# Thirteen matrix products whose result nobody reads, added to each attention iteration

## The chip, the cores and the metric

The program runs on one core of a Trainium2 chip. That core has a matrix engine (TensorE, PE in the profile; PEld is its loading of weights), a vector engine (VectorE, DVE), a scalar engine (ScalarE, ACT), a general engine (GpSimd, POOL) and the queue that issues DMAs (SyncE, SP). Each engine takes its instructions strictly in the order in which the program lists them, and the engines wait for each other through semaphores. TensorE writes its results into PSUM, here one tile `ps` of eight banks of 128 x 512 numbers each; VectorE and ScalarE read them there. The metric is the device time of one execution in microseconds (us), the median of several runs. TensorE's clock is granted by the chip at one of two levels, 1.2 or 2.4 GHz; the profile prints it as a share, 0.5 or 1.0.

## The reference

The network has six sublayers on an input `x` of 16 sequences, 512 tokens and 128 features. The change lies in the phase that computes the first three of them and the entry of the fourth:

```python
x = L0_attn_q
x = x + 0.5 * _L0_ffn_ref(_layernorm(x), theta, phi, ...)     # first small network
x = x + _L0_attn_ref(_layernorm(x), Wq, Wk, Wv, Wo)           # attention, 16 heads
x = x + 0.5 * _L0_ffn_ref(_layernorm(x), theta, phi, ...)     # the same small network again
...                                                           # two expert layers and a state-space mixer

def _L0_ffn_ref(x, theta, phi, theta_noise, phi_noise):
    real = einsum(x, cos(theta + theta_noise)); imag = einsum(x, sin(phi + phi_noise))
    return sqrt(real * real + imag * imag)

def _L0_attn_ref(q, Wq, Wk, Wv, Wo):
    xq, xk, xv = rope(q @ Wq), rope(q @ Wk), q @ Wv
    ...
    scores = softmax(xq @ xk * scale)
    return (scores @ xv) @ Wo
```

## The kernel before

The program has three phases, one after the other: `attention_phase`, a mixer phase and a last expert phase. The change touches the first alone.

`attention_phase` runs a software pipeline of 19 iterations (`ITERATIONS = BATCH + 3`), with three sequences in flight. Iteration `i` normalises and runs the small network on sequence `i` (the "new" half, slots of `x8` 0 to 3) and on sequence `i - 3` (the "old" half), projects queries and keys of sequence `i`, computes row maxima for sequence `i - 1`, and the exponentials, the sums with the values and the denominators of sequence `i - 2`. Attention proper runs in iterations 2 to 17 (`is_att`), the new half in 0 to 15, the old half from 3 on, so iterations 3 to 15 are alike and do everything.

An iteration has 64 slots `q`, each with one tile of attention. Every engine has its own loop over the same 64 slots, and a table, `ATTENTION_AT`, says in which slot each further step stands; that is an order written out by hand, not a scheduler's. In each slot TensorE computes one tile of scores (`shifted_scores`, L708) into bank 0 or 1, and one tile of scores for a maximum (`scores`, L724) into bank 2 or 3. ScalarE turns the first into numerators (`exponentials`, L506), VectorE reduces the second (`maximum`, L347). L708 of slot n waits for the exponential of slot n - 2, and L724 for the reduction of two tiles before, so that TensorE can never be more than two slots ahead of either. Every four slots follow the sum with the values (`values`, L746), and every eight the denominators (`denominators`, L755), which wait for sums that GpSimd makes (`add_pair`, L579).

Banks 4 and 5 are shared by all the rest. In the order of the slots: the values' projection (slots 0, 1, 7, 8; bank 5, copied out by ScalarE at L519, semaphore `v`), the attention's output (slot 4), the first transposes of the normalised tokens (`transposes`, L634, slot 16), the small network's products (slots 18 and 22; L650), which ScalarE squares (L478, semaphore `sq`), the second transposes (slot 36), and the projections of queries and keys (L665, slots 37 to 60). Between the squares and the second transposes ScalarE takes the square root (slot 25, L543, with an ACT_TABLE_LOAD before and after it), VectorE adds the residual (L320) and computes mean and variance (slots 25 to 29, L304 and L310 to L313), GpSimd forms the reciprocal deviations (L563, L566), and ScalarE normalises (`normalise`, L468, slots 31 to 34, and slots 11 to 14 for the first normalisation). Between slot 8 and slot 16, and between slot 22 and slot 36, nothing is written to bank 5 other than by the steps named.

Of the kernel before, what the change touches and what calls it, by code (L numbers as in the profile page):

```python
# [22 lines left out]
P = 128  # L23
BATCH, SEQ, D = 16, 512, 128
NT = SEQ // P
# [36 lines left out]
def count_choices(v, dve, sem, mark, gif, onehot, w, cnt_acc):  # L62
# [12 lines left out]
    "ffn": 18, "squares": 19, "ffn_b": 22, "squares_b": 22, "sqrt": 25, "resid": 25, "stats2": 27, "aggr2": 29,  # L75
    "xn2": 31, "turn2": 36, "evac2": 35, "gate": 37, "gate_in": 37, "next_hi": 50, "next_lo": 55, "gate_top": 41, "gate_count": 45,
    "project": (37, 38, 39, 40, 41, 42, 45, 46, 47, 49, 50, 51, 53, 56, 59, 60), "high_lag": 3, "low_lag": 2,
    "denominators_lag": 3, "maxima": 5,
}

HEAD_GROUPS = 6
# [2 lines left out]
def attention_phase(nc, ins, x3_out, n3_out, w, cnt_acc, later):  # L84
# [4 lines left out]
    with ExitStack() as ctx:  # L89
        def sb(name, shape, dt=F32):  # L90
            return ctx.enter_context(nc.sbuf_tensor(name, shape, dt))
# [15 lines left out]
        sq = sb("sq", [P, 2, 2, 2, D])  # L107
# [23 lines left out]
        ps = ctx.enter_context(nc.psum_tensor("ps", [P, 8, 512], F32))  # L131
# [6 lines left out]
        S = {n: ctx.enter_context(nc.semaphore("a_" + n)) for n in names}  # L138
# [17 lines left out]
        AT = ATTENTION_AT  # L156
# [17 lines left out]
        def is_new(i):  # L174
            return i < BATCH

        def is_att(i):
            return 2 <= i <= BATCH + 1

        def is_old(i):  # L180
            return 3 <= i
# [4 lines left out]
        def tiles(i):  # L186
            return [NT * h + t for h in halves(i) for t in range(NT)]
# [5 lines left out]
        def ffns_before(i):  # L193
            return sum(len(tiles(k)) // 2 for k in range(i))

        def maximum_at(i, q):

            m = SLOTS * (i - 1) + q - LAG
            return m if 0 <= m < BATCH * SLOTS else None

        def guard_at(i, q):
            m = SLOTS * (i - 1) + q - LAG
            half = SLOTS // 2
            return m // half - 1 if 0 < m <= BATCH * SLOTS and m % half == 0 else None
# [8 lines left out]
        with nc.Block(no_gpsimd_drain=True) as block:  # L213
# [406 lines left out]
            def _(pe):  # L620
                mm = nc.tensor.matmul
# [46 lines left out]
                def project_values(b, t):  # L668
                    if t:
                        pe.wait_ge(S["v"], NT * b + t)  # L670
                    else:
                        pe.wait_ge(S["pair_free"], 4 * NG * min(b + 2, BATCH))
                    xt = [x[:, b % 2, P * t:P * t + P] for x in (xnh, xnl)]
                    three_passes(ps[:, 5, :], xt, [w["wv"][:, c, :] for c in range(2)]).then_inc(S["v_ps"], 1)
# [23 lines left out]
                def shifted_scores(b, s, g):  # L698
                    j, kt = s // NT, s % NT
                    n = SLOTS * b + NG * s + g  # L700
                    if n == 0:
                        pe.wait_ge(S["ones"], HEAD_GROUPS)
                    if n >= 2:
                        pe.wait_ge(S["exp"], n - 1)
                    if s % (HEADS // 2) == 0 and g == 0:
                        pe.wait_ge(S["mrow_sent", 2 * s // HEADS], 16 * (b + 1))
                    h = NG * ring(b, j) + g
                    mm(ps[:, g % 2, :], kst[:, h, P * kt:P * kt + P], qst[:, h, :],  # L708
                       start=True, stop=True).then_inc(S["st"], 1)
# [6 lines left out]
                def scores(m):  # L716
                    b, s, t = m // SLOTS, m % SLOTS // NT, m % NT
                    j, g = s // NG, s % NG
                    if g == 0 and t == 0:
                        pe.wait_ge(S["stacked", ring(b, j)], stacked(b, j))  # L720
                    n = job_of["tile", m]
                    bank_read(n)
                    h = NG * ring(b, j) + g
                    mm(ps[:, 2 + n % 2, :], qst[0:3 * DH, h, P * t:P * t + P], kst[0:3 * DH, h, :],  # L724
                       start=True, stop=True).then_inc(S["s"], 1)

                def guard_row(k):
                    n = job_of["guard", k]
                    pe.wait_ge(S["s_read"], SLOTS // 2 * (k + 1))
                    bank_read(n)  # L730
                    h = HEADS // 2 * (k % 2)
                    for t in range(NT):
                        ins = nc.tensor.transpose(ps[0:HEADS // 2, 2 + n % 2, P * t:P * t + P],
                                                  mS[:, k // 2 % 2, t, h:h + HEADS // 2], w["ident"][:, :])
                    ins.then_inc(S["s"], 1)

                def values(b, s):
                    j, kt = s // NT, s % NT
                    pe.wait_ge(S["exp"], SLOTS * b + NG * (s + 1))
                    if s < NT:  # L740
                        pe.wait_ge(S["v"], NT * b + kt + 1)
                    if kt == 0 and NG * b + j:
                        pe.wait_ge(S["o"], NG * b + j)
                    for g in range(NG):
                        h = NG * g + j
                        ins = mm(ps[DH * g:DH * g + DH, 6, :], vt[:, kt, DH * h:DH * h + DH], pr[:, s % 2, g, :],  # L746
                                 start=kt == 0, stop=kt == NT - 1, skip_group_check=True)
                    ins.then_inc(S["pv"], 1)

                def denominators(b, n):  # L750
                    pe.wait_ge(S["prs"], NG * ((HEADS // 2 - 2) * b + n + 1))
                    if n % 2 == 0 and NG * b + n:
                        pe.wait_ge(S["den"], NG * b + n // 2)
                    for g in range(NG):
                        ins = mm(ps[DH * g:DH * g + DH, 7, :], w["ones"][:, 0:DH], prs[:, g, :],  # L755
                                 start=n % 2 == 0, stop=n % 2 == 1, skip_group_check=True)
                    ins.then_inc(S["dn"], 1)

                def denominators_directly(b, s):
                    kt = s % NT  # L760
                    if kt == 0:
                        pe.wait_ge(S["den"], NG * b + NG - 1)
                    for g in range(NG):
                        ins = mm(ps[DH * g:DH * g + DH, 7, :], w["ones"][:, 0:DH], pr[:, s % 2, g, :],
                                 start=kt == 0, stop=kt == NT - 1, skip_group_check=True)
                    ins.then_inc(S["dd"], 1)

                pe.wait_ge(S["ident_in"], 16)
                for i in range(ITERATIONS):
                    for q in range(SLOTS):  # L770
                        s, t = q // NT, q % NT
                        if is_att(i):
                            shifted_scores(i - 2, s, t)
                        if maximum_at(i, q) is not None:
                            scores(maximum_at(i, q))
                        if guard_at(i, q) is not None:
                            guard_row(guard_at(i, q))
                        if is_att(i) and s and t == 1:
                            values(i - 2, s - 1)
                        n, lag = q // (2 * NT), q % (2 * NT)  # L780
                        if is_att(i) and 0 < n < HEADS // 2 - 1 and lag == AT["denominators_lag"]:
                            denominators(i - 2, n - 1)
                        if is_att(i) and s > HEADS - NT and t == 3:
                            denominators_directly(i - 2, s - 1)
                        if is_att(i) and q in AT["values"]:
                            project_values(i - 2, AT["values"].index(q))
                        if is_old(i) and q == AT["output"]:
                            output(i - 3)
                        if q == AT["turn1"]:
                            transposes(i, 1)  # L790
                        if q == AT["ffn"]:
                            for k in range(2):
                                ffn(i, k)
                        if q == AT["ffn_b"]:
                            for k in range(2, len(tiles(i)) // 2):
                                ffn(i, k)
                        if q == AT["turn2"]:
                            transposes(i, 2)
                        if is_old(i) and q == AT["gate"]:
                            gate(i)  # L800
                        if is_new(i) and q in AT["project"]:
                            project(i, AT["project"].index(q) // 2, AT["project"].index(q) % 2)
                    if is_att(i):
                        values(i - 2, NG * NT - 1)
                        denominators_directly(i - 2, HEADS - 1)
# [1190 lines left out]
```

## Time and profile before

| what | value |
|---|---|
| median of three runs | 2530.32 us (2524.23 to 2531.66) |
| span of the profiled execution, first to last instruction | 2524.8 us |
| TensorE busy | 2163.5 us, 86% of the span |
| VectorE busy | 1827.8 us, 72% |
| ScalarE busy | 1410.7 us, 56% |
| GpSimd busy | 1455.5 us, 58% |

The page gives no time of the profiled execution other than its span, which lies inside the range of the three runs, 5.5 us below their median. TensorE has the largest share, but a share over the span mixes stages that have different limits. The rows that the argument needs are those of the iterations: how long each takes, which clock was granted in it, what TensorE does in the slots concerned, and what it waits for. A row of the timeline merges like instructions that follow each other; the text in brackets is the idle time of the engine just before the row, and what ended it.

### The profile page before, as it was taken

What the parts mean: (1) busy time and instruction counts of PE and PEld (TensorE: products, weight loads), DVE (VectorE), ACT (ScalarE), POOL (GpSimd) and SP (SyncE); (2) the same over time, 40 slices, a digit from 0 to 9 for tenths busy, and PEclk for the clock granted to TensorE, in tenths of its full rate; (3) what the DMA queues carried; (4) which work ended last, traced back from release to release, by engine and by line L of the source; (5) the groups of instructions that cost most, each with busy time, mean ns of one, the idle gap of its engine ahead of it and who ended that gap; (6) DMA issues with size and microseconds to landing.
All of it is one profiled execution on the core that took longest, in us unless ns stands there. A gap on an engine that the chain in (4) does not pass through costs nothing. (4 is left out here: it accounts for less than half of the span.)

```text
span 2524.8 us, 39953 instructions
## 1 busy us (share of the span) xinstructions
PE 2163.5 (86%) x14226; PEld 994.3 (39%) x14226; DVE 1827.8 (72%) x4240; ACT 1410.7 (56%) x2651; POOL 1455.5 (58%) x1264
## 2 busy tenths in 40 slices
PE   3689989989889889989989998569898899898878
PEld 1223333333323333323323322236566566665534
DVE  5777777777777777777777773358888888887668
ACT  2166566566566566566566566254555655556234
POOL 3366666665665665665665645146555656565358
PEclk9799999999999999999999999689999999999789
DMA  3221211112112112112112120100000000000033
GB/s 116 55 49 38 50 36 46 47 35 51 42 34 51 43 34 56 38 34 58 35 34 59 31 69 9 30 13 22 26 22 26 26 22 26 22 18 14 14 100 109
DMA packets 86598, 103.70 MB, mean 41 GB/s; under 512 B 10240, under 2 KB 68736, under 8 KB 86272
## 3 DMA queue, kind: packets, MB, share of 16 engines
q1 hardware_dynamic: 86400, 101.16, 15.3%
q8 instruction: 113, 1.85, 0.3%
q14 instruction: 85, 0.70, 0.1%
HBM read 29.55 MB, written 20.97 MB: 20 GB/s over the span
## 5 line engine op out<-in xcount | busy, mean ns | idle before, releaser
L347 DVE TENSOR_REDUCE mS<-ps 128x1 f32<-128x512 f32 x1024 | 676.9, 681 | 301.8 <-PE ps L724 297.3
L506 ACT ACTIVATE pr<-ps 128x512 f32<-128x512 f32 x1024 | 585.9, 597 | 383.7 <-PE ps L708 365.6
L579 POOL TENSOR_TENSOR prs<-pr 128x512 f32<-128x512 f32 x384 | 487.3, 1288 | 243.3 <-ACT pr L506 243.3
L708 PE MATMUL ps<-qst,kst 97*128 97x512 f16 x1024 | 397.2, 391 | 53.3 <-ACT pr L506 52.2
L724 PE MATMUL ps<-kst,qst 96*128 96x512 f16 x1024 | 400.4, 392 | 36.6 <-DVE mS L347 25.7
L746 PE MATMUL ps<-pr,vt 128*32 128x512 f32 x2048 | 279.6, 619 | 0.0
L708 PEld LDWEIGHTS ps<-qst,kst 97*128 97x128 f16 x1024 | 99.1, 98 | 419.3 <-ACT pr L506 307.3
L583 POOL TENSOR_TENSOR terms<-terms 128x512 f32<-128x512 f32 x128 | 162.4, 1268 | 69.3 <-DVE terms L340 69.3
L340 DVE TENSOR_TENSOR terms<-ps,shared 128x512 f32<-128x512 f32 x256 | 173.1, 678 | 34.9 <-POOL lo L588 29.7
L588 POOL TENSOR_TENSOR lo<-terms,hi 128x512 f16<-128x512 f32 x128 | 148.0, 1156 | 76.9 <-ACT hi L486 76.9
L724 PEld LDWEIGHTS ps<-kst,qst 96*128 96x128 f16 x1024 | 101.1, 99 | 150.4 <-DVE mS L347 80.1
L486 ACT CAST hi<-terms 128x512 f16<-128x512 f32 x128 | 78.8, 616 | 114.0 <-POOL terms L583 114.0
L755 PE MATMUL ps<-prs,ones 128*32 128x512 f32 x768 | 108.2, 637 | 33.9 <-POOL prs L579 33.9
L1394 ACT ACTIVATE m_sqy<-m_yzT 128x256 f32<-128x256 f32 x64 | 26.6, 415 | 179.3 <-DVE m_yzT L1205 179.2
L665 PE MATMUL ps<-xnh,wq 128*128 128x512 f16 x256 | 98.9, 390 | 31.3 <-DVE terms L340 22.4
L1491 POOL TENSOR_TENSOR m_own<-m_own 128x256 f32<-128x256 f32 x64 | 78.1, 1221 | 78.9 <-ACT m_own L1372 78.9
L1164 DVE TENSOR_TENSOR m_xv<-m_xr,m_coef 128x1536 f32<-128x1536 f32 x64 | 118.5, 1854 | 0.0
L1533 PE MATMUL m_ps<-m_xe,ew_hl 128*128 128x512 f16 x384 | 105.3, 395 | 9.8 <-DVE ew_hl L1240 4.2
L1486 POOL TENSOR_TENSOR m_rl<-m_rl 128x512 f32<-128x512 f32 x32 | 60.3, 1886 | 91.5 <-ACT m_rl L1398 91.5
L563 POOL TENSOR_TENSOR rstd<-veps,minus_half 128x8 f32<-128x8 f32 (+1 forms) x38 | 55.1, 1450 | 96.2 <-DVE veps L313 96.2
L665 PE MATMUL ps<-xnh,wk 128*128 128x512 f16 x256 | 97.2, 382 | 12.4 <-DVE terms L340 12.4
L571 POOL TENSOR_TENSOR xn<-sq 128x256 f32<-128x256 f32 x64 | 46.7, 749 | 100.4 <-ACT sq L478 100.3
(267 smaller groups left out, 4399.2 us busy)
## 6 DMA issues: line engine op xcount, KB each, us to landing
qst<-hi SPq DMA_DIRECT2D x128, 128.0 KB, 2.4
kst<-hi SPq DMA_DIRECT2D x128, 128.0 KB, 2.4
qst<-lo SPq DMA_DIRECT2D x64, 128.0 KB, 2.4
kst<-lo SPq DMA_DIRECT2D x64, 128.0 KB, 2.4
x<-in_q SPq DMA_DIRECT2D x16, 256.0 KB, 2.8
shared<-in_rope SPq DMA_DIRECT2D x1, 4096.0 KB, 14.4
x<-yold SPq DMA_DIRECT2D x16, 256.0 KB, 2.5
n<-kept SPq DMA_DIRECT2D x16, 256.0 KB, 2.1
```

The lines of the kernel that those rows point to most:

```text
L340: v.tensor_tensor(terms[:, p % 2, c, :], ps[:, 4 + c, :], w["rope"][:, 2 * kq + c, g, :], ALU.mult).then_inc(S["pair_free"], 1)
L347: v.tensor_reduce(mS[:, b % 2, t, s:s + 1], ps[:, 2 + n % 2, :], AX, ALU.max).then_inc(S["s_read"], 1)
L506: a.activation(pr[:, s % 2, g, :], ps[:, g % 2, :], ACT.Exp, scale=ATT_SCALE).then_inc(S["exp"], 1)
L579: g.tensor_tensor(prs[:, c, :], pr[:, 0, c, :], pr[:, 1, c, :], ALU.add).then_inc(S["prs"], 1)
L583: g.tensor_tensor(terms[:, p % 2, 0, :], terms[:, p % 2, 0, :], terms[:, p % 2, 1, :], ALU.add).then_inc(S["rot"], 1)
L588: g.tensor_tensor(lo[:, p // NG, p % NG, :], terms[:, p % 2, 0, :], hi[:, p // NG, p % NG, :], ALU.subtract).then_inc(S["lo"], 1)
L665: ins = mm(out, lhs[a], rhs[b], start=k == 0, stop=k == 2)
L708: mm(ps[:, g % 2, :], kst[:, h, P * kt:P * kt + P], qst[:, h, :], start=True, stop=True).then_inc(S["st"], 1)
L724: mm(ps[:, 2 + n % 2, :], qst[0:3 * DH, h, P * t:P * t + P], kst[0:3 * DH, h, :], start=True, stop=True).then_inc(S["s"], 1)
L746: ins = mm(ps[DH * g:DH * g + DH, 6, :], vt[:, kt, DH * h:DH * h + DH], pr[:, s % 2, g, :], start=kt == 0, stop=kt == NT - 1, skip_group_c ...
L755: ins = mm(ps[DH * g:DH * g + DH, 7, :], w["ones"][:, 0:DH], prs[:, g, :], start=n % 2 == 0, stop=n % 2 == 1, skip_group_check=True)
L1164: v.tensor_tensor(xv[:, t % 2].rearrange("p c h r q -> p c h (r q)"), xr[:, b % 2, t].rearrange("p (o h) r q -> p o h (r q)", o=1).to_broa ...
```

## The change

In 5 of the 64 slots of each attention iteration (iterations 2 to 17), ahead of that slot's other TensorE instructions, matrix products are issued: 2 in slot 14, 3 in slot 27, 2 in slot 31, 3 in slot 32, 3 in slot 33. Each multiplies a 128 x 128 piece of `wv` with the whole 128 x 512 of it (fp16, the form of the projections' products) into all of bank 5. Nothing reads that result: the transposes of slot 16 and of slot 36 overwrite it. The products of slot 14 stand behind a wait for the copies of the values (`v`), the others behind a wait for the squares of the iteration (`sq`), which are the last readers of bank 5 ahead of them. No other instruction is added, removed or moved.

```diff
-    "denominators_lag": 3, "maxima": 5,
+    "denominators_lag": 3, "maxima": 5, "unread": {14: 2, 27: 3, 31: 2, 32: 3, 33: 3},
...
+                def unread(i, n, lap):
+
+                    if lap == 1:
+                        pe.wait_ge(S["v"], NT * (i - 1))
+                    else:
+                        pe.wait_ge(S["sq"], ffns_before(i + 1))
+                    for _ in range(n):
+                        mm(ps[:, 5, :], w["wv"][:, 0, 0:P], w["wv"][:, 0, :], start=True, stop=True)
+
                 pe.wait_ge(S["ident_in"], 16)
                 for i in range(ITERATIONS):
                     for q in range(SLOTS):
                         s, t = q // NT, q % NT
+                        if is_att(i) and q in AT["unread"]:
+                            unread(i, AT["unread"][q], 1 if q < AT["turn1"] else 2)
                         if is_att(i):
                             shifted_scores(i - 2, s, t)
```

TensorE in iteration 4, slots 31 to 33 and the sum with the values behind them, before the change (L708 and L724 are a slot's two tiles of scores):

```order
L708 MATMUL ps<-qst,kst 128x512 [waits a_exp]
L724 MATMUL ps<-kst,qst 128x512 [waits a_s_read]
L708 MATMUL ps<-qst,kst 128x512 [waits a_mrow_sent1,a_exp]
L724 MATMUL ps<-kst,qst 128x512 [waits a_s_read]
L708 MATMUL ps<-qst,kst 128x512 [waits a_exp]
L724 MATMUL ps<-kst,qst 128x512 [waits a_s_read]
L746 MATMUL ps<-pr,vt 32x512 [waits a_exp]
```

The same engine and slots in the changed program, up to the last slot's scores (L775 is the line of the added products):

```order
L775 MATMUL ps<-wv 128x512 [waits a_sq]
L775 MATMUL ps<-wv 128x512
L708 MATMUL ps<-qst,kst 128x512 [waits a_exp]
L724 MATMUL ps<-kst,qst 128x512 [waits a_s_read]
L775 MATMUL ps<-wv 128x512 [waits a_sq]
L775 MATMUL ps<-wv 128x512 x2
L708 MATMUL ps<-qst,kst 128x512 [waits a_mrow_sent1,a_exp]
L724 MATMUL ps<-kst,qst 128x512 [waits a_s_read]
L775 MATMUL ps<-wv 128x512 [waits a_sq]
L775 MATMUL ps<-wv 128x512 x2
L708 MATMUL ps<-qst,kst 128x512 [waits a_exp]
L724 MATMUL ps<-kst,qst 128x512 [waits a_s_read]
```

Eight products now stand ahead of the scores of these three slots; the order of what was there is unchanged.

TensorE in slot 27 of the same iteration, with the denominators (L755) that end it, before:

```order
L708 MATMUL ps<-qst,kst 128x512 [waits a_exp]
L724 MATMUL ps<-kst,qst 128x512 [waits a_s_read]
L755 MATMUL ps<-prs,ones 32x512 [waits a_den,a_prs]
L755 MATMUL ps<-prs,ones 32x512 x3
L708 MATMUL ps<-qst,kst 128x512 [waits a_exp]
```

And in the changed program:

```order
L775 MATMUL ps<-wv 128x512 [waits a_sq]
L775 MATMUL ps<-wv 128x512 x2
L708 MATMUL ps<-qst,kst 128x512 [waits a_exp]
L724 MATMUL ps<-kst,qst 128x512 [waits a_s_read]
L755 MATMUL ps<-prs,ones 32x512 [waits a_den,a_prs]
L755 MATMUL ps<-prs,ones 32x512 x3
L708 MATMUL ps<-qst,kst 128x512 [waits a_exp]
```

Three products stand ahead of the slot's scores, and so ahead of the denominators, which wait for GpSimd.

## Rows read from the trace of the kernel before

**Rows 1.** The page: span, and granted clock in 40 slices (tenths)
```profile
span 2524.8 us, 39953 instructions
...
PEclk9799999999999999999999999689999999999789
```

**Rows 2.** Windows, one per iteration: length, busy by engine, granted clock, DMA
```profile
222.96:317.79 94.83, 86.23 (x478) 30.93 (x476) 68.93 (x155) 58.85 (x109) 58.52 (x50) 0.96 0.18 43
317.79:410.92 93.13, 83.03 (x477) 29.82 (x476) 68.75 (x155) 58.75 (x110) 58.52 (x50) 1.00 0.18 43
410.92:505.66 94.74, 86.12 (x477) 30.84 (x476) 68.80 (x155) 58.86 (x109) 58.52 (x50) 0.96 0.18 43
...
693.55:786.68 93.13, 84.47 (x477) 30.08 (x476) 68.82 (x155) 58.90 (x109) 58.53 (x50) 0.98 0.18 43
...
sum 1222.61, PE 1100.79 PEld 393.17 DVE 895.07 ACT 764.43 POOL 760.76; mean PE 84.68 PEld 30.24 DVE 68.85 ACT 58.80 POOL 58.52
```

**Rows 3.** Windows around slot 35, of iteration 4 and of iteration 5
```profile
354.50:358.00 3.50, 1.61 (x9) 0.38 (x12) 1.39 (x2) 3.50 (x9) 3.05 (x3) 1.00 0.25 57
...
447.70:451.10 3.40, 1.70 (x12) 0.38 (x12) 1.36 (x2) 3.40 (x9) 2.99 (x3) 1.00 0.68 157
451.10:454.60 3.50, 3.50 (x18) 1.83 (x11) 0.72 (x2) 1.60 (x4) 0.00 (x0) 0.51 0.00 0
```

**Rows 4.** Timeline of TensorE, iteration 4, slots 27 to 35: start, length, instruction
```profile
344.31 0.38 PE L708 MATMUL ps<-qst,kst 97*128 97x512 f16 x1
...
347.74 0.39 PE L708 MATMUL ps<-qst,kst 97*128 97x512 f16 x1 [1.04 <-ACT pr L506]
...
350.21 0.38 PE L708 MATMUL ps<-qst,kst 97*128 97x512 f16 x1
351.10 0.39 PE L724 MATMUL ps<-kst,qst 96*128 96x512 f16 x1 [0.51 <-DVE mS L347]
...
352.52 0.39 PE L724 MATMUL ps<-kst,qst 96*128 96x512 f16 x1 [0.81 <-DVE mS L347]
...
353.12 0.39 PE L724 MATMUL ps<-kst,qst 96*128 96x512 f16 x1
353.44 1.07 PE L746 MATMUL ps<-pr,vt 128*32 128x512 f32 x8
355.41 0.39 PE L708 MATMUL ps<-qst,kst 97*128 97x512 f16 x1 [0.91 <-ACT pr L506]
```

**Rows 5.** Timeline of ScalarE, iteration 4: last squares, first normalisation of slot 31
```profile
341.18 0.60 ACT L478 ACTIVATE sq<-ps 128x512 f32<-128x512 f32 x1 [0.27 <-PE ps L650]
...
353.99 0.88 ACT L468 ACTIVATE xn<-ynew,shift,rstd 128x128 f32<-128x128 f32 x2 [2.72 <-POOL shift L566]
```

**Rows 6.** Timeline of TensorE: projections at the full clock, scores at half of it
```profile
363.53 0.38 PE L665 MATMUL ps<-xnl,wq 128*128 128x512 f16 x1
363.75 0.38 PE L665 MATMUL ps<-xnh,wq 128*128 128x512 f16 x1
...
452.30 0.61 PE L708 MATMUL ps<-qst,kst 97*128 97x512 f16 x1
452.70 0.63 PE L724 MATMUL ps<-kst,qst 96*128 96x512 f16 x1
```

**Rows 7.** Timeline of TensorE, iteration 4, slot 16
```profile
329.69 0.39 PE L708 MATMUL ps<-qst,kst 97*128 97x512 f16 x1 [0.64 <-ACT pr L506]
```

**Rows 8.** Timeline of VectorE, iteration 4: maxima of slots 30 to 34
```profile
351.77 2.48 DVE L347 TENSOR_REDUCE mS<-ps 128x1 f32<-128x512 f32 x4
356.05 0.69 DVE L347 TENSOR_REDUCE mS<-ps 128x1 f32<-128x512 f32 x1 [1.80 <-PE ps L724]
```

**Rows 9.** Timeline of TensorE, iteration 16, slots 27 and 28
```profile
1470.78 1.06 PE L755 MATMUL ps<-prs,ones 128*32 128x512 f32 x8
1471.95 0.39 PE L708 MATMUL ps<-qst,kst 97*128 97x512 f16 x1
```

**Rows 10.** Window of iteration 17, slots 27 to 35
```profile
1546.80:1557.00 10.20, 9.49 (x36) 1.28 (x32) 1.89 (x11) 7.14 (x14) 6.12 (x6) 0.50 0.09 27
```

## The prediction, made before the changed kernel ran

> **What bounds the kernel now.** I read the page first, for the clock: most slices of the granted clock print 9 or more, so TensorE runs at 2.4 GHz nearly everywhere, but a 9 can hide short falls [rows 1]. Next I cut the attention phase into windows of one iteration each, 13 of them alike [rows 2]. They take one of two lengths: 93.13 us in six, some 94.7 us or a little more in seven. TensorE's instruction count hardly differs, 477 or 478; what differs is the granted clock. The two that keep 1.00 take 93.13 us. Of the eight at 0.98, with one fall, four take 93.13 and four about 94.7, and the three at 0.96, with more, are long. So it matters where a fall lies.
>
> Zooming in shows the two places. One is slot 28, the other slots 35 and 36. In iteration 5 TensorE works 1.70 us of the 3.40 us before 451.1; then 3.50 us follow in which it is busy throughout at 0.51, its 1.2 GHz level [rows 3]. Iteration 4 has as sparse a stretch, 1.61 of 3.50 us, and the clock stays at 1.00 behind it [rows 3]. So the sparse stretch is needed for a fall, and does not decide alone. TensorE is sparse there because it waits in short pieces for the exponentials and the maxima, 0.5 to 1.0 us each [rows 4]; ScalarE itself had waited 2.72 us for the deviations to come through VectorE and GpSimd [rows 5]. The chain that sets an iteration in slots 25 to 34 is square root, residual, statistics, deviations, normalisation; TensorE has room in it. From slot 36 on TensorE has no such room (3.50 busy of 3.50 in the fall [rows 3]), and a half clock there costs time. A fall in slot 28 is caught up before ScalarE gets its deviations, and costs nothing.
>
> **What the falls cost.** Thirteen windows sum to 1222.61 us; thirteen at 93.13 would be 1210.69 [rows 2]. The difference, **11.9 us**, is all that a steady clock can give back in these iterations.
>
> **What the change adds.** Thirteen products in 16 iterations are 208. Their form is that of the projections, which follow each other at 0.22 us (363.53 to 363.75); the scores of slot 36 in iteration 5, at half the clock, stand 0.40 us apart [rows 6]. So an iteration gets 13 x 0.22 = 2.9 us of TensorE work, 46 us in all, and twice that at the low level. What matters is how much lies beside other work:
>
> - Slot 14, two products, 0.43 us: TensorE then waits 0.64 us for an exponential in slot 16 [rows 7]. Cost nothing, 0.43 us if that cover were gone.
> - Slot 27, three, 0.65 us: its L708 goes from 344.31 to 344.96, and the L708 of slot 28 waits for its exponential until 347.74 anyway, 1.04 us of it idle [rows 4]. Nothing.
> - Slot 31, two: L708 goes from 350.21 to 350.64, and L724 still waits for the reduction that ended its wait at 351.10 [rows 4]. Its exponential comes 0.4 us later, which ScalarE covers with its 2.72 us of waiting [rows 5].
> - Slot 32, three: L708 from 351.32 (0.22 behind 351.10) to 351.97; L724 waits until 352.52 as before [rows 4]. Nothing.
> - Slot 33, three: L708 from 352.74 to 353.39, L724 from 353.12 to 353.61, the sum with the values (L746), 0.32 behind it, from 353.44 to 353.93, done at 355.0. L708 of slot 34 waits for an exponential until 355.41 [rows 4]. VectorE's last maximum of the row at 351.77 ends some 0.5 us later, inside the 1.80 us that it idles before 356.05 [rows 8]. Nothing.
>
> The added waits are for `v` and for `sq`. What is queued behind each is the slot's L708 and L724, and so both ScalarE and VectorE. The last squares end at 341.78, 2.5 us before slot 27 [rows 4, 5], so `sq` does not hold; `v` is complete once ScalarE's copy of slot 8 is done, and TensorE is at most two slots ahead of ScalarE. Cost of the waits: nothing, for the length of an issue the trace has no separate row. No DMA and no other queue is moved.
>
> The iterations with one half alone are tighter. In iteration 16 (iteration 2 is its like) slot 28's L708 starts at 1471.95, 0.11 us after the denominators end at 1471.84 [rows 9]: 0.65 us of products there can push it by up to 0.54. I take 0.5 for each of the two, 1.0 together, between 0 and 1.1. In iteration 17 the clock is at 0.50 for 10.2 us and TensorE is busy 9.49 of them [rows 10]; eight products at 0.40 are 3.2 us, less the 0.71 idle, 2.5 us, if the low clock stays, and a small gain if the products keep it up. I take 0.5, between -1 and 2.5.
>
> **Sum.** Gain 11.9, cost 1.5: **10.4 us less**. The profiled execution has a span of 2524.8 [rows 1] and would come to 2514.4. The median of the runs stands 5.5 us above it, which no row explains; later phases have falls of their own (the slices with 6 to 8 [rows 1]) that this change does not address. I carry the difference over: 2530.3 - 10.4 = **2519.9, forecast 2520**.
>
> **Does it do what it says?** The weak step is that the eight products in slots 31 to 33 end at 353.4, more than 4 us before 358.0, the point that answers in iteration 4 to the 451.1 of iteration 5, one length of 93.13 earlier [rows 2, 3]. The sparse stretch keeps its own few instructions; only L746 slides 0.49 us into it, 0.49 on top of 1.61 [rows 3, 4]. In slot 28 the products stand at the fall, but a fall there was free. I think the added work is enough in most positions: the stretch with 1.61 passed once even without it, and now what stands before it is denser and its first part busier.
>
> The row and the rule part here. TensorE never idles longer than 1.04 us in one piece in these slots [rows 4], and the clock fell [rows 3]. The Trainium skill, "TensorE: Matmul & The Clock Gate", section "Why this matters for your kernels", tells one to avoid long idle gaps between bursts of matmuls; by that alone these slots would never have lost the clock, the products would be mere load, and the time would be that of rival two. The trace does not bear it out.
>
> **Rivals.**
> 1. *Part of the falls stay.* Half of the seven long iterations remain: gain 6.0, cost 1.5, **2526**. For it: slots 34 and 35 get no product. Against: L746 slides in.
> 2. *The falls stay as they are*, or others take their place: no gain, cost 1.5, **2532**. For it: the likeness of the stretches in iterations 4 and 5, which shows that position decides. Against: eight products are 1.7 us in a region where TensorE was idle for 2.2 us (0.51, 0.81, 0.91 [rows 4]).
> 3. *Slower: the products of slots 31 to 33 come onto the chain.* L724 behind them feeds VectorE's four maxima, which run without a gap from 351.77 to 354.25 [rows 8]; if these were what the iteration waits for, 8 x 0.22 = 1.7 us in each of 16 iterations are 28 us, less 11.9: **+16, 2546**. It decides from 0.74 us exposed per iteration (11.9 / 16). Against: the deviations leave VectorE before 351.77, and every engine has a wait behind these slots.
>
> **How the numbers follow.** Forecast 0.55, rival one 0.22, rival two 0.12, rival three 0.11. The median of three runs varies too: the runs of before span 7.4 us, and 0.3% (7.6 us) is about what a measurement of this kernel can tell from no change. Faster by more than that means below 2522.7: four in five of the forecast's outcomes and a third of rival one's, **0.52**; slower above 2537.9: **0.11**; the rest, **0.37**, within. The forecast's own range is 2513 to 2525. For 8 in 10 I go from the fastest run with the whole gain, 2524.2 - 11.9 = 2512, to rival two, 2532.
>
> **What would show it.** Right: the thirteen like windows all at 1.00 and 93.13 us; L708 of slots 28 and 34 starting where they did, relative to the iteration; no wait before L775. Half right: windows of 94.7 with 0.98 that remain, with the low clock at slot 36. Wrong: windows above 93.13 at clock 1.00 (products on the chain), or L775 at 0.40 spacing, which means that they run at the low clock and are pure load. Wrong as well would be a gain in the iterations that the mixer or the last phase takes back, by falls at other points of their rows.

## The result, and the profile after

The changed kernel took a median of 2520.7 us (2518.35 to 2524.12, six runs) beside 2530.2 of the kernel before on the same chip: ratio 0.9966, interval 0.9954 to 0.9977. So it is 9.5 us faster by the medians. The profiled execution took 2522.25 us, 1.85 of it outside its span.

The page of the changed kernel, span and granted clock in 40 slices, which answers to [rows 1]:

```profile
span 2520.4 us, 40369 instructions
...
PEclk8799999999999999999999999689999999999789
```

The span is 4.4 us shorter, less than the medians, and the clock line looks as it did: the falls inside an iteration are too short for its slices. The instructions are 416 more, 208 products with one weight load each. One window per iteration (length, busy by engine with counts, granted clock, DMA share, GB/s; iterations 4, 7 and 8, and the sum of 3 to 15) answers to [rows 2]:

```profile
314.80:407.92 93.12, 85.52 (x490) 31.13 (x489) 68.83 (x155) 58.84 (x109) 58.53 (x50) 1.00 0.18 43
...
594.21:688.96 94.75, 87.15 (x490) 32.00 (x489) 68.84 (x155) 58.84 (x109) 58.56 (x50) 0.98 0.18 43
688.96:782.10 93.14, 85.54 (x490) 31.12 (x489) 68.85 (x155) 58.84 (x110) 58.55 (x50) 1.00 0.18 43
...
sum 1215.68, PE 1116.82 PEld 406.74 DVE 894.96 ACT 764.92 POOL 761.14; mean PE 85.91 PEld 31.29 DVE 68.84 ACT 58.84 POOL 58.55
```

Ten of the thirteen like iterations have 93.12 to 93.17 us at clock 1.00 with 13 products more, and three (7, 9 and 11) have 94.75 to 94.77 with one fall each; before, seven were long. The sum gives 1222.61 - 1215.68 = 6.9 us back, where 11.9 were to be had. All falls at slot 28 are gone, and part of those at slot 35 is left. Two windows of iteration 7 show such a fall, as [rows 3] did for iteration 5 before:

```profile
631.10:634.50 3.40, 2.00 (x15) 0.38 (x12) 1.42 (x3) 3.40 (x9) 2.87 (x3) 1.00 0.34 78
634.50:637.90 3.40, 3.40 (x18) 1.93 (x11) 0.69 (x1) 1.48 (x4) 0.00 (x0) 0.50 0.02 5
```

TensorE works 2.00 us of the 3.40 ahead of the fall (1.70 before), and then the whole of 3.40 at half the clock. The timeline of TensorE in iteration 4, slots 14, 16 and 27 to 34, answers to [rows 4] and [rows 7] (start, length, instruction; in brackets the idle time just before and what ended it):

```profile
324.85 0.61 PE L775 MATMUL ps<-wv 128*128 128x512 f16 x2
...
326.69 0.39 PE L708 MATMUL ps<-qst,kst 97*128 97x512 f16 x1 [0.36 <-ACT pr L506]
...
341.31 0.81 PE L775 MATMUL ps<-wv 128*128 128x512 f16 x3
341.96 0.38 PE L708 MATMUL ps<-qst,kst 97*128 97x512 f16 x1
...
344.74 0.39 PE L708 MATMUL ps<-qst,kst 97*128 97x512 f16 x1 [1.02 <-ACT pr L506]
...
347.21 0.60 PE L775 MATMUL ps<-wv 128*128 128x512 f16 x2
...
349.75 0.81 PE L775 MATMUL ps<-wv 128*128 128x512 f16 x3
350.40 0.38 PE L708 MATMUL ps<-qst,kst 97*128 97x512 f16 x1
350.62 0.38 PE L724 MATMUL ps<-kst,qst 96*128 96x512 f16 x1
350.93 1.07 PE L746 MATMUL ps<-pr,vt 128*32 128x512 f32 x8
352.41 0.39 PE L708 MATMUL ps<-qst,kst 97*128 97x512 f16 x1 [0.42 <-ACT pr L506]
```

This iteration starts 3.00 us earlier than before (306.07 instead of 309.07). With that taken off, L708 of slot 16 stands where it did [rows 7], L708 of slot 27 is 0.65 later and that of slot 28 is not; L708 of slot 33 is 0.66 later, L746 0.49 later, and L708 of slot 34 is not: its idle time has gone from 0.91 to 0.42. No row of L775 has a wait.

The gain of 6.9 is not all that moved. From before to after, in this pair of executions: first row of iteration 2, 0.4 us earlier; iterations 3 to 15, 6.9 less; iterations 2, 16 and 17, 1.0 less; the stretch from the start of the mixer to its first products, 3.4 more; the rest 0.5 more; in sum 4.4 less. The mixer's stretch, which the change does not touch, in a window of the changed kernel:

```profile
1615.55:1696.38 80.83, 56.41 (x307) 30.35 (x308) 36.97 (x79) 36.03 (x65) 27.00 (x23) 0.76 0.05 14
```

The kernel before took 77.46 us there, with the same counts within one, at clock 0.81; the profiles of the twelve experiments below have 76.6 to 77.7.

### The profile page after: what moved, and what is told of

Read it like the earlier page. It is cut to its first block and busy times, and to the rows that moved or that the text cites. A ratio compares the mean times of both kernels' runs of the same rounds, so it can differ in the third digit from the quotient of the medians.

```text
span 2520.4 us, 40369 instructions
## 1 busy us (share of the span) xinstructions
PE 2188.4 (87%) x14434; PEld 1016.3 (40%) x14434; DVE 1827.5 (73%) x4240; ACT 1411.2 (56%) x2651; POOL 1455.9 (58%) x1264
## 5 line engine op out<-in xcount | busy, mean ns | idle before, releaser
L708 PE MATMUL ps<-qst,kst 97*128 97x512 f16 x1024 | 391.4, 385 | 44.1 <-ACT pr L506 43.4
L724 PE MATMUL ps<-kst,qst 96*128 96x512 f16 x1024 | 395.5, 387 | 28.2 <-DVE mS L347 16.5
L746 PE MATMUL ps<-pr,vt 128*32 128x512 f32 x2048 | 273.3, 606 | 0.0
L708 PEld LDWEIGHTS ps<-qst,kst 97*128 97x128 f16 x1024 | 98.7, 97 | 381.2 <-ACT pr L506 271.6
L724 PEld LDWEIGHTS ps<-kst,qst 96*128 96x128 f16 x1024 | 100.7, 98 | 140.4 <-DVE mS L347 63.8
L755 PE MATMUL ps<-prs,ones 128*32 128x512 f32 x768 | 104.2, 615 | 24.5 <-POOL prs L579 23.2
```

## The experiments

All start from the changed kernel. There were three sets of four, in the order of the numbers: e1 to e4, e5 to e8, e9 to e12. The ratios are to the kernel before on the same chip (medians 2527.3, 2527.7 and 2526.7 us). "Long" counts, among the thirteen like windows, those lengthened to between 94.6 and 95.4 by a fall at slots 33 to 37; falls at slot 28 alone leave a window at 93.1. Counts and sums are those of one profiled execution. The iterations' windows, here and in [rows 2], start 8.7 us into the iteration.

| kernel | products | median us | ratio, interval | falls at slot 28 | long | sum of 13 |
|---|---|---|---|---|---|---|
| before | none | 2526.7 to 2530.2 | 1 | 6 | 7 | 1222.61 |
| changed | 14, 27, 31 to 33 | 2520.7 | 0.9966 [0.9954, 0.9977] | 0 | 3 | 1215.68 |
| e5, the same | 14, 27, 31 to 33 | 2521.7 | 0.9976 [0.9966, 0.9985] | 0 | 5 | 1218.89 |
| e1 | the same, 8 columns each | 2527.3 | 1.0003 [0.9991, 1.0014] | 6 | 7 | 1222.09 |
| e8 | 27 | 2526.8 | 0.9996 [0.9987, 1.0006] | 0 | 7 | 1222.00 |
| e7 | as changed, iterations 3 to 15 alone | 2523.1 | 0.9981 [0.9970, 0.9992] | 0 | 4 | 1217.24 |
| e9 | 27, 31 to 33 | 2523.1 | 0.9985 [0.9975, 0.9995] | 0 | 4 | 1217.45 |
| e2 | 31 to 33 | 2515.0 | 0.9950 [0.9934, 0.9965] | 3 | 1 | 1213.17 |
| e11, the same | 31 to 33 | 2517.3 | 0.9969 [0.9956, 0.9983] | 3 | 1 | 1212.23 |
| e10 | 14, 31 to 33 | 2519.7 | 0.9975 [0.9966, 0.9985] | 3 | 0 | 1210.94 |
| e3 | 27, 32 to 35 | 2517.3 | 0.9964 [0.9951, 0.9978] | 0 | 0 | 1211.03 |
| e6, the same | 27, 32 to 35 | 2515.1 | 0.9950 [0.9933, 0.9966] | 0 | 0 | 1211.02 |
| e12 | 32 to 35 | 2513.8 | 0.9958 [0.9940, 0.9976] | 3 | 0 | 1210.56 |
| e4 | 14, 27, three times those of 31 to 33 | 2538.5, one run | none | 0 | 0 | 1226.57 |

**e1: is it the work or the order?** The products keep their places, waits and number, but write 8 columns instead of 512.

```diff
-                        mm(ps[:, 5, :], w["wv"][:, 0, 0:P], w["wv"][:, 0, :], start=True, stop=True)
+                        mm(ps[:, 5, 0:8], w["wv"][:, 0, 0:P], w["wv"][:, 0, 0:8], start=True, stop=True)
```

> The same 13 products stand in the same slots behind the same waits, but each streams 8 columns instead of 512. Theory (the work itself keeps TensorE's clock up): the falls come back, about seven of the thirteen like iterations take some 94.7 us again, and the time is that of the kernel before, 2528 to 2533. Rival (the order, the waits or the later start of the scores behind the products do it): windows as in the changed kernel, 93.13 us in ten or more of thirteen, time 2518 to 2523.

Measured: 2527.3 us, 0.7 below the range, but that of the kernel before on the same chip: no gain. Windows of iterations 3 and 4, and the sum:

```profile
222.59:317.36 94.77, 86.29 (x490) 31.46 (x489) 68.87 (x155) 58.87 (x110) 58.59 (x50) 0.96 0.18 43
317.36:410.52 93.16, 83.23 (x490) 30.39 (x489) 68.77 (x155) 58.75 (x110) 58.58 (x50) 1.00 0.18 43
...
sum 1222.09, PE 1102.80 PEld 400.98 DVE 894.45 ACT 764.51 POOL 761.45; mean PE 84.83 PEld 30.84 DVE 68.80 ACT 58.81 POOL 58.57
```

490 matmuls as in the changed kernel, and yet seven long windows and six falls at slot 28, as before. The waits and the issues are free within the interval, and what recovers the time is the 512 columns of the products. This run does not tell their work from the later start that it gives the scores behind them (0.65 us in slot 27, 0.08 here); e3 does.

**e2 and e11: the eight products of slots 31 to 33 alone.**

```diff
-    "denominators_lag": 3, "maxima": 5, "unread": {14: 2, 27: 3, 31: 2, 32: 3, 33: 3},
+    "denominators_lag": 3, "maxima": 5, "unread": {31: 2, 32: 3, 33: 3},
```

> Only the eight products of slots 31 to 33; those of slots 14 and 27 are gone. Theory (a fall in slot 28 is free, and the gain is that of slot 35): falls at slot 28 return in some iterations at 93.13 us, falls at slot 35 stay at 0 to 4 of thirteen, time as the changed kernel, 2517 to 2524. Rival (the products of slot 27 carry part of the gain, because a fall there disturbs what follows): more than four iterations at 94.7, time 2524 to 2530.

Measured: 2515.0 us, 2.0 below the range and the lowest median of its set, with five products fewer. The windows of iterations 5, 10 and 15:

```profile
411.42:504.56 93.14, 85.72 (x485) 30.82 (x484) 69.12 (x155) 58.96 (x110) 58.54 (x50) 0.98 0.18 43
...
877.12:971.03 93.91, 84.78 (x485) 30.54 (x484) 69.60 (x155) 58.84 (x109) 58.57 (x50) 1.00 0.18 43
...
1343.56:1438.33 94.77, 86.24 (x485) 31.21 (x484) 68.84 (x155) 58.84 (x110) 58.53 (x50) 0.98 0.17 40
```

Iteration 5 has a fall, at slot 28, and 93.14 us. Iteration 15 has the one fall at slot 35 that is left, and is long. (Iteration 10, at 93.91 and clock 1.00, is another thing: VectorE is busy 0.77 us more there with as many instructions.) The timeline of TensorE in iteration 5, which starts at 402.7, with its fall at slot 28:

```profile
441.37 0.48 PE L708 MATMUL ps<-qst,kst 97*128 97x512 f16 x1 [1.03 <-ACT pr L506]
...
443.05 1.93 PE L746 MATMUL ps<-pr,vt 128*32 128x512 f32 x8
...
448.50 1.07 PE L746 MATMUL ps<-pr,vt 128*32 128x512 f32 x8
449.50 0.39 PE L708 MATMUL ps<-qst,kst 97*128 97x512 f16 x1
```

The same place of iteration 10, which starts at 868.4 and has no fall:

```profile
913.25 1.06 PE L746 MATMUL ps<-pr,vt 128*32 128x512 f32 x8
914.73 0.39 PE L708 MATMUL ps<-qst,kst 97*128 97x512 f16 x1 [0.42 <-ACT pr L506]
```

After a fall at slot 28 (the first L746 takes 1.93 us instead of 1.07) TensorE is late: the next L746 comes 45.8 us into the iteration instead of 44.85, and slot 34 follows with no gap. That pushes work into the sparse stretch ahead of slot 36. From here on I had a second question: are the products of slot 27, which take the free falls away, of any use?

> Slots 31 to 33 alone once more. Theory: at most two long iterations, no iteration with falls at both slot 28 and slot 35, time 2512 to 2518. Rival (the single long iteration of the other execution was chance): three or more, 2518 to 2524.

Measured in the third set: 2517.3 us, three free falls, one long window (iteration 7). The same picture.

**e3 and e6: five products moved to where the work was thin.** Those of slots 14 and 31 go, slots 34 and 35 get two each.

```diff
-    "denominators_lag": 3, "maxima": 5, "unread": {14: 2, 27: 3, 31: 2, 32: 3, 33: 3},
+    "denominators_lag": 3, "maxima": 5, "unread": {27: 3, 32: 3, 33: 3, 34: 2, 35: 2},
```

> Again 13 products per iteration, but the two of slot 14 and the two of slot 31 stand in slots 34 and 35: 3 in slot 27, 3 in 32, 3 in 33, 2 in 34, 2 in 35. Theory (the falls that are left at slot 35 are left because the stretch of slots 34 and 35 got no product): all thirteen like iterations at 1.00 and 93.13 us, no fall, some 5 us less than the changed kernel's profiled execution, time 2513 to 2520. Rival (the falls that are left come from chance position and no placement ends them): 2 to 4 long iterations, time 2518 to 2524. Second rival (products in slots 34 and 35 delay the scores that ScalarE waits for): iterations above 93.3 us at clock 1.00, time above 2522.

Measured: 2517.3 us, and all thirteen windows at 93.14 to 93.17 and 1.00. Timeline of TensorE in iteration 4, from the sum with the values to slot 35, and the sum of the windows:

```profile
350.03 1.06 PE L746 MATMUL ps<-pr,vt 128*32 128x512 f32 x8
351.03 0.61 PE L775 MATMUL ps<-wv 128*128 128x512 f16 x2
351.52 0.39 PE L708 MATMUL ps<-qst,kst 97*128 97x512 f16 x1
351.75 0.38 PE L724 MATMUL ps<-kst,qst 96*128 96x512 f16 x1
351.96 0.59 PE L775 MATMUL ps<-wv 128*128 128x512 f16 x2
352.77 0.39 PE L708 MATMUL ps<-qst,kst 97*128 97x512 f16 x1 [0.21 <-ACT pr L506]
...
sum 1211.03, PE 1113.84 PEld 402.49 DVE 895.11 ACT 763.77 POOL 761.71; mean PE 85.68 PEld 30.96 DVE 68.85 ACT 58.75 POOL 58.59
```

The products stand in the idle time of slots 34 and 35 and no fall remains. Nothing there starts later for it: L708 of slots 34, 35 and 36 starts 46.35, 47.60 and 49.55 us into iteration 4, in the kernel before at 46.34, 47.59 and 49.54. So it is the work in the idle time, and not a delay, that keeps the clock here. Part is lost elsewhere: iteration 16 takes 80.2 us instead of 77.8, with falls at slots 41 and 48 that neither before nor the changed kernel has. Products in slots 34 and 35 are not the whole of that: e8 and e9, which have none there, show one such fall, at slot 49, and 79.7 us.

> The kernel with products in slots 34 and 35 once more. Theory (those products end the falls wherever the stretch lies): thirteen like iterations at 93.15 again, no fall among them, and the spread of its times lies outside them; time 2511 to 2522. Rival (the clean trace was a lucky one): one to three long iterations.

Measured: 2515.1 us, again no fall in the thirteen, sum 1211.02, and again two falls in iteration 16 (80.2 us).

**e4: what if the products are too many?** Those of slots 31 to 33 three times.

```diff
-    "denominators_lag": 3, "maxima": 5, "unread": {14: 2, 27: 3, 31: 2, 32: 3, 33: 3},
+    "denominators_lag": 3, "maxima": 5, "unread": {14: 2, 27: 3, 31: 6, 32: 9, 33: 9},
```

> 24 products instead of 8 in slots 31 to 33 (6, 9, 9), 2 and 3 in slots 14 and 27 as in the changed kernel: 5.2 us instead of 1.7. Theory (the room there ends when the sum with the values passes slot 34's exponential): by the steps of the timeline the denominators of slot 35 start 1.05 us late, so the like iterations take 94.1 to 94.3 us at clock 1.00, none of them with a fall, and the time is 2518 - 5 + 16, so 2527 to 2536. Rival (the products are covered further, by later waits in slots 36 to 63): 93.13 us. Rival (they were on the chain all along): 93.13 + 16 x 0.216 = 96.6 us.

Measured: 2538.5 us in one run. Window of iteration 6:

```profile
510.95:605.24 94.29, 88.34 (x506) 32.94 (x505) 68.83 (x155) 59.06 (x109) 58.54 (x50) 1.00 0.18 43
```

No fall, and 1.16 us more in each like iteration: this is what the slower rival looks like. TensorE's timeline in iteration 4 has no wait left from the products of slot 32 on:

```profile
356.50 2.11 PE L775 MATMUL ps<-wv 128*128 128x512 f16 x9
...
358.88 2.10 PE L775 MATMUL ps<-wv 128*128 128x512 f16 x9
...
361.35 1.07 PE L746 MATMUL ps<-pr,vt 128*32 128x512 f32 x8
362.35 0.39 PE L708 MATMUL ps<-qst,kst 97*128 97x512 f16 x1
```

16 further products at 0.22 us are 3.5 us, of which 1.16 lengthened the iteration, so some 2.3 us of room were left behind the eight. The iterations' figure was as expected; the total came 2.5 us above its range, since iterations 2 and 16 grew more (91.6 and 80.4 us).

**e5: the changed kernel again,** with no edit.

> The changed kernel once more, for another execution's trace. Theory (the stretch of slots 34 and 35 got no product, so falls there depend on how it happens to lie): 0 to 5 of the thirteen like iterations at about 94.75 us and the rest at 93.13, at other iterations than 7, 9 and 11; no fall at slot 28; time 2517 to 2524. Rival (three of thirteen is a fixed property of the program): the same three iterations again.

Measured: 2521.7 us, five long windows (4, 6, 11, 13, 15; only 11 was long in the first execution) instead of three, sum 1218.89: a gain of 3.7 there. Yet the span is 2520.4 again, since what the first execution lost in the mixer is absent here:

```profile
1620.19:1696.84 76.65, 52.51 (x308) 27.48 (x309) 36.96 (x79) 36.03 (x65) 26.98 (x23) 0.82 0.05 15
```

**e7: products in iterations 3 to 15 alone.**

```diff
-                        if is_att(i) and q in AT["unread"]:
+                        if 3 <= i < BATCH and q in AT["unread"]:
```

> The products only in the thirteen like iterations 3 to 15; iterations 2, 16 and 17, which carry one half or none of the small network, have none. The prediction gave these three a cost of 1.5 us. Theory of the prediction: iterations 2, 16 and 17 get shorter than in the changed kernel by 0.5 us each, and the time is about 1.5 us less, 2515 to 2522. Rival (there the products cost nothing or help the clock): iteration 16 as in the kernel before, 77.8, and a fall of the clock in slots 27 to 35 of iteration 17 for some 10 us as there; time 2518 to 2525.

Measured: 2523.1 us, above what I had expected of it and inside what the rival said, so no saving shows in the median. In the profile iterations 2, 16 and 17, up to the mixer, take 272.8 us, and in the two of the changed kernel 273.6 and 273.1: 0.3 to 0.8 less where 1.5 was expected. Iteration 17, slots 27 to 35, without products:

```profile
1538.80:1549.00 10.20, 9.38 (x36) 1.28 (x32) 1.75 (x11) 7.14 (x15) 6.11 (x6) 0.50 0.09 27
```

The same stretch of the changed kernel:

```profile
1539.00:1549.20 10.20, 9.29 (x40) 2.31 (x40) 1.19 (x9) 6.57 (x14) 6.11 (x6) 0.67 0.10 28
```

With the eight products the clock there is 0.67 instead of 0.50. The iteration is not shorter for it: up to the mixer it takes 109.6 us, and 109.2 in e7.

**e8: slot 27 alone.**

```diff
-    "denominators_lag": 3, "maxima": 5, "unread": {14: 2, 27: 3, 31: 2, 32: 3, 33: 3},
+    "denominators_lag": 3, "maxima": 5, "unread": {27: 3},
```

> Only the three products of slot 27. Theory (a fall in slot 28 is free): no falls at slot 28, falls at slot 35 in five to eight of the thirteen like iterations, time as the kernel before, 2524 to 2532. Rival (slot 27's products matter): three or fewer long iterations and 2517 to 2523.

Measured: 2526.8 us, ratio 0.9996. The falls at slot 28 are gone, seven long windows are left, sum 1222.00. So a fall at slot 28 is indeed free.

**e9: without slot 14.**

```diff
-    "denominators_lag": 3, "maxima": 5, "unread": {14: 2, 27: 3, 31: 2, 32: 3, 33: 3},
+    "denominators_lag": 3, "maxima": 5, "unread": {27: 3, 31: 2, 32: 3, 33: 3},
```

> The changed kernel without the two products of slot 14. With slots 31 to 33 alone one of thirteen iterations was long, in two executions of the changed kernel three and five. Theory (slot 27's products end a free fall at slot 28 that would have pushed the sum with the values of slot 33 late enough to fill slot 34): as the changed kernel, no fall at slot 28, two to five long iterations, time 2518 to 2524. Rival (slot 14's products are what differs): zero or one long iteration, time 2512 to 2518.

Measured: 2523.1 us, no fall at slot 28, four long windows. The products of slot 14 are not what keeps the long ones.

**e10: without slot 27.**

```diff
-    "denominators_lag": 3, "maxima": 5, "unread": {14: 2, 27: 3, 31: 2, 32: 3, 33: 3},
+    "denominators_lag": 3, "maxima": 5, "unread": {14: 2, 31: 2, 32: 3, 33: 3},
```

> The changed kernel without the three products of slot 27. Theory (slot 27's products cost a shelter): some falls at slot 28, each in an iteration of 93.13 us without a fall at slot 35, at most two long iterations, time 2512 to 2518. Rival (slot 14, or chance): three to five long iterations, 2518 to 2524.

Measured: 2519.7 us (2515.4 to 2523.8). Window of iteration 6, with a fall at slot 28, and the sum:

```profile
502.51:595.65 93.14, 86.06 (x487) 31.10 (x486) 69.10 (x155) 59.07 (x110) 58.53 (x50) 0.98 0.18 43
...
sum 1210.94, PE 1107.02 PEld 401.55 DVE 895.46 ACT 766.97 POOL 761.09; mean PE 85.16 PEld 30.89 DVE 68.88 ACT 59.00 POOL 58.55
```

The trace is as expected: three free falls come back (iterations 6, 9, 13), and no window is long. The median is not; it lies 1.7 us above the range, and 4.3 above the time of the profiled execution, 2515.4 us. Where the other executions spent that was not recorded, so this stays open.

**e12: the moved products without slot 27,** ten in all.

```diff
-    "denominators_lag": 3, "maxima": 5, "unread": {14: 2, 27: 3, 31: 2, 32: 3, 33: 3},
+    "denominators_lag": 3, "maxima": 5, "unread": {32: 3, 33: 3, 34: 2, 35: 2},
```

> The ten products of slots 32 to 35 (3, 3, 2, 2), none in slots 14, 27, 31. Theory: falls at slot 28 are back and free, none at slot 35, all thirteen like iterations at 93.15, so the time is that of the kernel with 13 products there, 2511 to 2519. Rival (slot 27's products are needed): some iterations above 93.3 us, time above 2519.

Measured: 2513.8 us (2510.4 to 2518.7), the lowest median of all. Window of iteration 10, with a fall at slot 28, and the sum:

```profile
874.40:967.53 93.13, 85.99 (x487) 31.12 (x486) 69.01 (x155) 58.84 (x110) 58.54 (x50) 0.98 0.18 43
...
sum 1210.56, PE 1108.36 PEld 399.96 DVE 894.97 ACT 764.00 POOL 760.95; mean PE 85.26 PEld 30.77 DVE 68.84 ACT 58.77 POOL 58.53
```

Thirteen windows of 93.10 to 93.13. Its interval reaches over those of e2 and e6, so that it is better than these is not shown; in its own set it lies 6 us below e10 and 9 below e9. Whether the four products of slots 34 and 35 would do alone was not run.

## Why the prediction was right, and where it was not

The time was right, 2520.7 for 2520; that it came so close is luck. The span of the profiled execution was to come to 2514.4 us and came to 2520.4, and the 5.5 us by which the median stood above the span before, which were carried over unexplained, shrank to 0.3: two misses of 6.0 and 5.2 cancel. In e5, the same kernel, the median fell by 6.1 us (2527.7 to 2521.7), not by 10.4. Of the terms of the sum, the gain was put too high and the cost of the half iterations too high as well; the mixer's 3.4 us had no term.

**What bounds the kernel** held: the iterations have two lengths, a fall at slot 35 costs 1.6 us, one at slot 28 nothing. e8 shows the second by itself (six free falls removed, ratio 0.9996 [0.9987, 1.0006]), e2, e10, e11 and e12 show it again from the other side (falls at slot 28 in windows of 93.1). Of the 11.9 us some 0.8 were not the clock's: iteration 15 took 95.43, with VectorE busy 69.53 us instead of 68.8, where the like fall in e1 and e8 left 94.64.

**The products' cost, slot by slot,** held to 0.02 us in the rows of iteration 4: each of the five places is covered, and no product waits. e1 shows that the waits cost nothing that can be told (1.0003). Of the room at slots 31 to 33 the prediction had claimed 1.7 us; e4 found some 2.3 behind that. Rival three was real in its mechanism, but far off.

**The step that failed is "does it do what it says",** the one that was called weak: the forecast took the whole 11.9 us, and 6.9 and 3.7 came in the two executions. Rival one, half of the long windows, described the trace better than the forecast did: three and five of seven remain. The reason against it, that L746 slides into the sparse stretch, was too little: 1.70 us of work ahead of a fall became 2.00, and the fall came [rows 3]. e3, e6 and e12 show what was lacking: with four products in slots 34 and 35 themselves no long window is left, in 39, and the sums of the thirteen windows give 11.6, 11.6 and 12.1 us back, the whole of what the prediction had put there.

**The products of slot 27 work against the others,** in some positions. The prediction had them free, which they are by themselves (e8). But in the kernels that have them with those of slots 31 to 33 (the changed one, e5, e7, e9) 16 of 52 windows are long, and in those that have 31 to 33 without them (e2, e10, e11) 2 of 39 are. In these three, nine windows have a fall at slot 28, and none of the nine has one at slot 35.

The counts overstate it, since the windows of one trace do not stand alone: a long one puts all that follow 1.6 us later, and nine of the 16 come two iterations behind another. Where in its window a fall starts, by the trace's record of the granted clock, tells more. In the kernel before and in e1, falls at slot 28 that start 29.95 to 30.27 us into the window have one at slot 35 behind them, 10.24 us later, in all five windows; the seven that start at 30.34 to 30.63 have none. Without slot 27's products, five of the nine falls at slot 28 start in the first range (29.96 to 30.15), and there is no fall behind them. With these products, four falls at slot 35 start 40.22 to 40.29 us in, which is 10.24 behind that range. The other twelve start at 39.88 to 40.12, 10.24 behind places where no kernel here has a fall at slot 28 (the earliest starts at 29.95), and the two of e2 and e11 lie there too (40.06, 39.93). So at like positions slot 27's products bring out four falls of four, against none of five without them; the other twelve are not theirs by this comparison, though seven of them follow those four at steps of two iterations.

The rows show what differs. A fall at slot 28 in the kernel before leaves TensorE only 0.19 us late at the next L746 (35.84 us into the window of iteration 5, 35.65 in iteration 4 [rows 4]):

```profile
446.76 1.06 PE L746 MATMUL ps<-pr,vt 128*32 128x512 f32 x8
```

With the eight products it is 0.95 us late, with its work pressed against slot 34. In e10, iteration 6, the 3.40 us that answer to those ahead of the fall in iteration 7 of the changed kernel hold 2.93 us of work instead of 2.00, and the clock stays:

```profile
539.40:542.80 3.40, 2.93 (x20) 0.54 (x20) 2.08 (x3) 3.40 (x9) 2.88 (x3) 1.00 0.77 175
542.80:546.20 3.40, 3.40 (x32) 1.72 (x24) 1.60 (x3) 2.87 (x7) 0.00 (x0) 1.00 0.00 0
```

So at these positions neither does alone: the fall at slot 28 without the eight products left the one at slot 35 in five of five, the eight without the fall in four of four, both together in none of five.

**The half iterations** were put at 1.5 us of cost, between -1 and 3.6. Measured against before they gave 1.0 back in the first execution (iteration 2: 86.62 for 87.66; 16: 77.37 for 77.78; 17, up to the mixer: 0.5 more) and 1.5 in e5 (0.1 and 0.75 more, then 2.3 less). In iteration 17 the products help the clock, which the prediction held possible and did not take, but the time followed only in e5, which has no fall at its slots 27 to 35 (106.8 us up to the mixer; 109.1 before). In iteration 2 they do cost: 86.62 against 85.89 in e7, both without a fall, so 0.7 for the 0.5 that was put there, as far as one execution of each tells; what outweighed it in the first execution is a fall at its slots 1 to 5 that before had and it did not.

**What the mixer takes back.** The prediction named this among the signs of being wrong, and the first execution shows it: 3.4 us at clock 0.76 instead of 0.81. e5, of the same kernel, does not (76.65 at 0.82). So it is no steady price of the change; among fourteen profiles it stands alone (all others have 76.6 to 77.7), a spread from one execution to the next like that of the long windows. What decides it was not tested.

**The clock.** In [rows 4], of iteration 4, TensorE idles in pieces of 0.51 to 1.04 us; in iteration 5, as sparse ahead of slot 36, the clock falls to 0.51 [rows 3], and to 0.50 in the changed kernel. The Trainium skill, "TensorE: Matmul & The Clock Gate", section "A second HAM failure mode: psum-queue depth-cycling", describes this kind: frequent short idle times between groups of matmuls that go round the PSUM banks make the clock swing, at a loss of throughput. This trace agrees with the swing; with the loss it agrees at slot 35 (1.6 us), and not at slot 28, where a fall left 93.13 us as they were.

## What to carry to other kernels

Before paying for a steady clock, find out which falls cost anything: compare the length of the stage with and without the fall, and fill only the sparse stretch just ahead of a place where TensorE has no slack. Put the filler into the idle time itself (slots 34 and 35 here), not some us ahead of it, and do not pay to remove free falls: taking one away can bring out a costly one behind it. Compare falls at like positions, not by counts alone, where one fall shifts what comes after it. When the terms of a sum depend on falls that differ from one execution to the next, one profile gives their size no better than by half: 6.9 and 3.7 us here, from the same kernel.

## What was not expected of the hardware

A fall of the clock that costs nothing can go with the absence of one that costs 1.6 us (nine of nine windows in e2, e10 and e11, five of them where the kernel before had both). That the delay which it leaves behind is the reason is read from the rows; the delay was not varied alone. And a like iteration was some 0.77 us longer at clock 1.00 in e2 (93.91 for 93.14) and 0.76 once in e4 (95.06 for 94.30); in e2 VectorE was busy 0.77 us more with as many instructions, and in the kernel before iteration 15 shows the like. Its cause was not looked for.
